# Sums of squares of the key and query pieces 4 to 11 made by ScalarE instead of GpSimd and VectorE

## The chip, the core and the metric

One core of a Trainium2 chip runs the whole program. The metric is the device time of one execution in microseconds (us). Engines are named as in the profile: PE is TensorE's matmul (PEld its weight load), DVE is VectorE, ACT is ScalarE, POOL is GpSimd, SP is SyncE.

## What is computed

Two residual layers over x of shape (4, 256, 256), with a context of shape (4, 256, 128). Layer 0 has a selective state-space mixer and a quantised feed-forward; layer 1 has cross attention with 16 heads of 128 columns and a routed feed-forward of 8 experts. The change lies in the cross attention, whose queries and keys are scaled by their root mean square:

```python
def rmsnorm(x, g, eps=EPS):
    var = jnp.mean(jnp.square(x), axis=-1, keepdims=True)
    return x * jax.lax.rsqrt(var + eps) * g
...
    q = (hidden_states @ Wq).reshape(B, Sq, H, D)
    k = (encoder_hidden_states @ Wk).reshape(B, Skv, H, D)
...
    q = rmsnorm(q, gq)
    k = rmsnorm(k, gk)
    scores = jnp.einsum('bqhd,bkhd->bhqk', q, k) * scale
    attn = jax.nn.softmax(scores, axis=-1)
```

## The kernel before

**Order of the work.** Every engine runs one fixed list of steps. A planner writes the lists: each step (name, number) has a due time, from the table `AT` and, for the steps around the start of the attention, from the hand-written `FIRST_ORDER`; `in_order` sorts each engine's steps by due time and emits them. So a step that waits holds everything behind it on its engine. Engines meet through counting semaphores.

**Pieces.** The projections of keys and queries come in 64 pieces, 16 for each of the four sequences: piece p makes 128 tokens of four heads (128 x 512 numbers), p % 4 being 0 or 1 for keys and 2 or 3 for queries. A piece passes through these steps:

- PE, `piece` (L668): three or six matmuls (L489) into PSUM bank 6, once that bank is free. The bank is freed by the semaphore `raw_done`.
- ACT, `piece` (L1069): for p below 4 four activations (Square with an accumulator, L1082), one for each head, read the PSUM bank and leave the sums of squares in `rr`; then, for every p, a copy of the bank to `praw[p % 4]` in SBUF (L1085), which raises `raw_done`.
- POOL, `square` (L1746), for p of 4 and up: squares `praw` into `psq` (L1752).
- DVE, `piece_stats` (L1454), for p of 4 and up: sums `psq` for each head (L1461); for every p: the mean plus epsilon (L1464).
- POOL, `piece_pow` (L1754): power of -0.5 (L1763), and for keys the product with `praw` (L1767).
- PE, `piece_T` (L688): four transposes into bank 7 (L695); DVE (ACT for p below 4) copies them out (L1481 for keys, L1483 for queries).

**Heads.** 64 heads follow, interleaved with the pieces: `scores` on PE (L707), the row maximum on DVE (`head_max`: L1489, then the scaling L1494), the exponentials on ACT (`softmax`, L1092), the reciprocal on DVE (L1499), the normalisation on POOL (L1772), transposes on PE (L719) copied out by ACT (L1100), values on PE (L732), copied out by DVE (L1505), and the output projection on PE (L743).

**Neighbours of pieces 4 to 11.** Pieces 0 and 1, and 2 and 3, are made while the state-space scan is still running (its steps: L1320 on DVE, L980 on ACT, L1707 on POOL). Pieces 4 to 11 are made at the start of the attention, together with the quantised feed-forward of sequence 1: `f_up` on ACT is two Gelu activations from PSUM banks 6 and 7 (L1042) and one from SBUF (L1047), `f_square` (L1051) a Square with an accumulator, all with another activation table than the exponentials, so a table load stands on each side. On DVE there are `f_peak` (L1393), `f_scale` (L1360 to L1363), `f_scale2` (L1367, L1368, L1403) and `f_round` (L1408, L1409); on POOL `wq_low` (L1717) makes the low part of the query weights, needed by PE from piece 10 on.

The lists around this place, as `in_order` makes them (number behind the name; unchanged by the change):

- ACT: scores0 piece4 scores1 piece5 piece6 piece7 piece8 scores2 f_up2 probs_T0 piece9 f_square2 scores3 probs_T1 piece10 scores4 f_up3 probs_T2 piece11 f_square3 scores5 probs_T3 piece12.
- DVE: head_max1 x1(3) piece4 piece5 piece_T4 f_xqT1 piece6 scores1 piece_T5 piece7 head_max2 piece_T6 piece8 scores2 head_max3 piece_T7 piece9 scores3 f_peak2 values0 head_max4 piece_T8 piece10 f_scale2 scores4 values1 head_max5 piece_T9 piece11 f_scale2(2) scores5 f_peak3 f_round2 values2 head_max6. (`scores` on DVE is the reciprocal.)
- POOL: scores0 piece4 piece_pow4 piece5 piece_pow5 piece6 piece_pow6 piece7 piece8 piece_pow7 wq_lo4 scores1 piece_pow8 piece9 wq_lo5 scores2 piece_pow9 piece10 f_peak2 wq_lo6 scores3 piece_pow10 piece11 wq_lo7 scores4 piece_pow11 piece12. (`scores` on POOL is the normalisation, `piece` the square.)
- PE: piece7 piece_T5 piece8 scores2 piece_T6 probs_T0 f_up2 piece9 scores3 piece_T7 probs_T1 values0 piece10 scores4 piece_T8 probs_T2 f_up3 project_out0 values1 piece11 scores5 piece_T9 probs_T3 project_out1 values2 piece12 scores6 piece_T10 probs_T4 project_out2 f_hT2.

Of the kernel before, what the change touches and what calls it, by code (L numbers as in the profile page):

```python
# [20 lines left out]
ACT = mybir.ActivationFunctionType  # L21
AX = mybir.AxisListType

P = 128
# [84 lines left out]


def squares_by_act(p):
    return p < 4


def before_heads(pos):
# [130 lines left out]
def build(nc, d):  # L246
    with ExitStack() as ctx:
# [6 lines left out]
        ps = ctx.enter_context(nc.psum_tensor("ps", [P, 8, 512], F32))  # L254
# [113 lines left out]
        praw = [work[:, 512 * i:512 * i + 512] for i in range(4)]  # L368
        psq = [work[:, 2048 + 512 * i:2560 + 512 * i] for i in range(2)]
# [31 lines left out]
        s = {}  # L401
# [500 lines left out]
        def _(act):  # L902
# [166 lines left out]
            def piece(p):  # L1069
                act.wait_ge(s["piece_done"], p + 1)  # L1070
                if p >= 4:
                    act.wait_ge(s["pT_done"], p - 3)
                    act.wait_ge(s["psq_done"], p - 3)
                if p == 0:
                    act.wait_ge(s["G_done"], H // 2)
                if p == 2:
                    act.wait_ge(s["fhq"], 2)
                if squares_by_act(p):
                    if p == 0:
                        act.wait_ge(s["dcorr"], 8)  # L1080
                    for a in range(GRP):
                        last = act.activation(psq[p % 2][:, a * P:a * P + P], ps[:, 6, a * P:a * P + P], ACT.Square,  # L1082
                                              accum_out=rr[:, p % 4, a:a + 1])
                    last.then_inc(s["psq_done"], 1)
                act.copy(praw[p % 4], ps[:, 6, :]).then_inc(s["raw_done"], 1)  # L1085

            def softmax(n):
                act.wait_ge(s["hmax"], 2 * n + 2)
# [81 lines left out]
            def piece_evac(p):  # L1170
# [10 lines left out]
                else:  # L1181
                    act.copy(dst, src).then_inc(s["pT_evac"], 1)

            mine = dict(f_xqT=f_xqT, f_hT=f_hT, piece_T=piece_evac, abs=soft_abs, expm=soft_exp, onep=soft_1p, relu=soft_relu, ln=soft_ln, hi=soft_hi, B=B_out, C=C_out, exp=decay,
                        ucopy=u_copy, quant=quantise, wk_hi=wk_high, wq_hi=wq_high,
                        c_lnT=c_lnT, piece=piece, scores=softmax, probs_T=PT_half, f_up=f_up, f_square=f_square, G=value_out, a_lnT=a_lnT,
                        m_route=m_route, z_route=m_route, z_table=z_table, w_split=w_split, s_silu=s_silu, s_hid=s_hid)
            in_order("act", mine)
# [16 lines left out]
        def _(dve):  # L1205
# [248 lines left out]
            def piece_stats(p):  # L1454
                dve.wait_ge(s["psq_done"], p + 1)
                if p >= 4:
                    dve.wait_ge(s["prv_done"], p - 3)
                if squares_by_act(p):
                    dve.sem_inc(s["prs"], 1)
                else:  # L1460
                    dve.tensor_reduce(rr[:, p % 4, :], psq[p % 2].rearrange("p (a c) -> p a c", a=GRP), AX.X, ALU.add  # L1461
                                      ).then_inc(s["prs"], 1)
                    dve.wait_ge(s["prs"], 2 * p + 1)
                dve.tensor_scalar(rr[:, p % 4, :], rr[:, p % 4, :], 1.0 / P, EPS, ALU.mult, ALU.add).then_inc(s["prs"], 1)  # L1464

            def piece_evac(p):
# [169 lines left out]
            def b_hT_out(k):  # L1636
                dve.wait_ge(s["hidT_done"], AHEAD + k + 1)
                if k >= 2:
                    dve.wait_ge(s["down_done"], AHEAD + k - 1)
                dve.tensor_copy(bh[k % 2], ps[0:F2, 4 + k % 2, 0:DM]).then_inc(s["hid_lo"], 1)  # L1640

            mine = dict(corr=soft_corr, less=soft_less, delta=soft_delta, du=soft_du, lo=soft_lo, dbu=dbu, scan=scan, y_out=y_out, y_gate=y_gate, x1=x1, c_stat=c_ln, c_xn=c_xn, c_lnT=c_lnT, piece=piece_stats, head_max=head_max, scores=head_recip, piece_T=piece_evac, values=U_out,
                        project_out=y_ready, f_stat=f_stat, f_norm=f_norm, f_quant=f_quant, f_xqT=f_xqT, f_peak=f_peak,
                        f_scale=f_scale, f_scale2=f_scale2, f_round=f_round, f_hT=f_hT, f_down=f_down, a_stat=a_ln, a_xn=a_xn, a_lnT=a_lnT,
# [32 lines left out]
        def _(pool):  # L1677
# [68 lines left out]
            def square(p):  # L1746
                if squares_by_act(p):
                    return
                pool.wait_ge(s["raw_done"], p + 1)
                if p >= 2:  # L1750
                    pool.wait_ge(s["prs"], 2 * (p - 2) + 1)
                pool.tensor_tensor(psq[p % 2], praw[p % 4], praw[p % 4], ALU.mult).then_inc(s["psq_done"], 1)  # L1752

            def piece_pow(p):  # L1754
                G_, kind = divmod(p, 4)
                pool.wait_ge(s["prs"], 2 * p + 2)
                if kind >= 2:
                    if G_ >= RING:
                        pool.wait_ge(s["exps"], 2 * GRP * (G_ - RING + 1))
                    dst = rq[:, G_ % RING, :, kind - 2]  # L1760
                else:
                    dst = rv[:, p % 4, :]
                pool.tensor_tensor(dst, rr[:, p % 4, :], nhalf[:, 0:GRP], ALU.pow).then_inc(s["prv_done"], 1)  # L1763
                if kind < 2:
                    pool.wait_ge(s["prv_done"], p + 1)
                    pr = praw[p % 4].rearrange("p (a c) -> p a c", a=GRP)
                    pool.tensor_tensor(pr, pr, rv[:, p % 4, :].unsqueeze(2).to_broadcast([P, GRP, P]), ALU.mult  # L1767
                                       ).then_inc(s["pnorm"], 1)
# [29 lines left out]
            def store(k):  # L1798
# [3 lines left out]
                                        ).then_inc(s[f"stored{k % NYB}"], 16)  # L1802

            mine = dict(hc=times_c, pool_dbu=dbu, wk_lo=wk_low, wq_lo=wq_low, c_stat=c_ln, piece=square, piece_pow=piece_pow, scores=normalise, f_stat=f_stat, f_norm=f_norm2, f_peak=f_chain,
                        a_stat=a_ln, m_stat=m_ln, m_xn=m_copy, m_scatter=m_scatter, z_stat=m_ln, z_xn=m_copy, z_scatter=m_scatter, w_low=w_low)
            in_order("pool", mine)
# [60 lines left out]
```

## Time and profile before

| | us |
|---|---|
| median of 3 runs | 669.12 |
| the three runs | 669.09, 669.12, 672.43 |
| the profiled execution | 672.38 |
| its span in the trace | 670.5 |
| busy: PE / DVE / POOL / ACT | 571.7 / 486.4 / 425.1 / 358.0 |
| granted TensorE clock, mean share of full speed | 0.951 |

The profiled execution is one execution and has its own time, 3.26 us above the median. Its span leaves 1.9 us outside the trace. The busy figures are totals over the span; an engine that is busy 85% of the span may still wait for another one in a given stage. Views used below: the page's parts; the chain of waits that ended last; the timeline of one engine (start, duration, engine, line, operation, output<-input, count, and in brackets how long the engine stood idle before it and what released it); the table of stretches; and the view of one source line.

### The profile page before, as it was taken

Reading aid. Unit: us, or ns where it says so; the run is one execution under the profiler, and the core shown is the slowest. Engines: PE = TensorE matmul, PEld = TensorE weight load, DVE = VectorE, ACT = ScalarE, POOL = GpSimd, SP = SyncE. Lnnn points to the kernel's source line nnn. Section 1 sums busy time; section 2 is a strip of 40 time slices with the busy share of each in tenths; the row PEclk is TensorE's granted clock in tenths of the full one; section 3 lists DMA queues with packets and bytes.
Section 4 is the critical chain, followed back from the end, with each engine's and each line's share of the span. In section 5 each row is a group of like instructions: output and inputs, shape, how many; then the busy total and the mean of one; then the engine's idle time right before and its main releaser. Section 6 shows DMA issues by size and latency. Waiting matters only on the chain.

```text
span 670.5 us, 9544 instructions
## 1 busy us (share of the span) xinstructions
PE 571.7 (85%) x2690; PEld 429.6 (64%) x2690; DVE 486.4 (73%) x1078; ACT 358.0 (53%) x799; POOL 425.1 (63%) x416
## 2 busy tenths in 40 slices
PE   5779778866695788999998979989999998889993
PEld 3444434533353577777777868878887886669982
DVE  4688889979897478786898867987667753534435
ACT  2987876676262483447743458534554457224430
POOL 1087879677394876667766957768876857404440
PEclk9988899987798798999999989999999999989997
DMA  8796011000001000000000000042000220035124
GB/s 293 280 355 206 0 63 57 7 0 1 0 0 32 0 1 0 1 1 1 0 1 9 25 1 1 1 168 74 9 1 1 86 57 1 32 99 148 64 78 166
DMA packets 12922, 38.93 MB, mean 58 GB/s; under 512 B 2720, under 2 KB 9248, under 8 KB 11016
## 3 DMA queue, kind: packets, MB, share of 16 engines
q1 hardware_dynamic: 11000, 33.21, 14.7%
q0 software_dynamic: 1872, 5.12, 2.2%
q8 instruction: 23, 0.38, 0.2%
q14 instruction: 27, 0.22, 0.1%
HBM read 32.15 MB, written 15.51 MB: 71 GB/s over the span
## 4 chain that ended last, share of the span: by engine, by line
PE 39%; DVE 16%; issue 6%; POOL 4%; ACT 3%; SPq 1%; DMA 1%; DVEq 0%; POOLq 0%; ACTq 0%
PE ps L489 9%; PE ps L707 6%; PE ps L732 5%; PE ps L743 4%; DVE hs L1489 3%; PE ps L865 3%; PE ps L719 2%; PE ps L779 2%; PE ps L695 2%; DVE rr L1461 2%; DVE x L1660 1%; DVE stage L1481 1%; ACT work L1092 1%; PE ps L821 1%; DVE stage L1483 1%
## 5 line engine op out<-in xcount | busy, mean ns | idle before, releaser
L1092 ACT ACTIVATE work<-ps,hs,rq 128x256 f32<-128x256 f32 x128 | 71.1, 560 | 112.4 <-DVE hs L1494 112.3
L1707 POOL TENSOR_TENSOR work<-work,bcz 128x512 f32<-128x512 f32 x64 | 81.9, 1288 | 21.7 <-DVE work L1320 21.6
L562 PE MATMUL ps<-work,nwin 128*128 128x512 f32 x128 | 72.7, 652 | 13.2 <-DVE stage L1326 7.1
L1752 POOL TENSOR_TENSOR work<-work 128x512 f32<-128x512 f32 x60 | 62.4, 1040 | 28.4 <-ACT work L1085 27.9
L1489 DVE TENSOR_REDUCE hs<-ps 128x2 f32<-128x512 f32 x64 | 44.0, 688 | 43.4 <-PE ps L707 43.3
L1772 POOL TENSOR_TENSOR work<-work,hs 128x512 f32<-128x512 f32 x64 | 66.7, 1042 | 11.8 <-DVE hs L1499 11.8
L743 PE MATMUL ps<-G,work 128*128 128x256 f32 x256 | 67.3, 386 | 4.1 <-DVE work L1505 4.0
L1085 ACT COPY work<-ps 128x512 f32<-128x512 f32 x64 | 37.7, 589 | 57.1 <-PE ps L489 57.0
L732 PE MATMUL ps<-work,ctxn 128*128 128x256 f32 x256 | 67.6, 387 | 0.0
L707 PE MATMUL ps<-stage 128*128 128x256 f32 x256 | 66.5, 383 | 0.4 <-DVE work L1320 0.4
L489 PE MATMUL ps<-rA,xT 128*128 128x512 f32 x192 | 57.5, 437 | 7.1 <-DVE x L1419 3.2
L707 PEld LDWEIGHTS ps<-stage 128*128 128x128 f32 x256 | 48.7, 191 | 10.0 <-issue 1.2
L585 PE MATMUL ps<-rA,sel 128*128 128x512 f32 x64 | 49.4, 772 | 4.3 <-DVE work L1320 4.2
L1320 DVE TENSOR_TENSOR_SCAN work<-ps,work 128x512 f32<-128x512 f32 x43 | 51.8, 1210 | 1.1 <-ACT ps L980 0.8
L732 PEld LDWEIGHTS ps<-work,ctxn 128*128 128x128 f32 x256 | 47.8, 192 | 6.0
L1763 POOL TENSOR_TENSOR rv<-rr,nhalf 128x4 f32<-128x4 f32 x32 | 33.5, 1045 | 27.0 <-DVE rr L1464 26.6
L743 PEld LDWEIGHTS ps<-G,work 128*128 128x128 f32 x256 | 44.4, 193 | 9.2 <-DVE work L1505 5.3
L980 ACT ACTIVATE ps<-ps,nacol 128x510 f32<-128x510 f32 x64 | 42.7, 670 | 13.7 <-PE ps L585 13.5
L489 PEld LDWEIGHTS ps<-rA,xT 128*128 128x128 f32 x192 | 37.0, 197 | 18.3 <-DVE x L1419 4.0
L1763 POOL TENSOR_TENSOR rq<-rr,nhalf 128x4 f32<-128x4 f32 x32 | 33.8, 1058 | 20.9 <-DVE rr L1464 20.1
L580 PE MATMUL ps<-rA,sel 128*128 128x512 f32 x64 | 32.5, 508 | 16.6 <-DVE work L1310 6.8
L1461 DVE TENSOR_REDUCE rr<-work 128x4 f32<-128x512 f32 x60 | 40.5, 676 | 7.0 <-POOL work L1752 6.8
(271 smaller groups left out, 1391.8 us busy)
## 6 DMA issues: line engine op xcount, KB each, us to landing
slots<-in_fill SPq DMA_DIRECT2D x8, 1028.0 KB, 18.9
eraw<-in_gu SPq DMA_DIRECT2D x1, 2816.0 KB
stage<-in_w SPq DMA_DIRECT2D x2, 1024.0 KB, 10.0
G<-in_Wo SPq DMA_DIRECT2D x1, 2048.0 KB, 13.0
eraw<-by_slot SPq DMA_DIRECT2D x2, 1024.0 KB, 6.0
G<-slots SPq DMA_DIRECT2D x13, 128.5 KB, 2.6
work<-slots SPq DMA_DIRECT2D x10, 128.5 KB, 2.1
sraw<-in_sh SPq DMA_DIRECT2D x1, 1088.0 KB
```

Of the source, the lines that this page charges most:

```text
L489: last = pe.matmul(out, a, r, start=(n == 0), stop=(n == len(terms) - 1))
L562: pe.matmul(ps[:, Y_BANK, :], nwin[:, P - CH - CH * jj:2 * P - CH - CH * jj], hC[n % HC], start=(jj == 0), stop=(jj == JT - 1)).then_inc(s ...
L707: last = pe.matmul(ps[:, n % 2, qt * S:qt * S + S], qT[:, G_ % RING, a, qt * P:qt * P + P], kT[:, G_ % RING, a, :], start=True, stop=True)
L732: last = pe.matmul(ps[:, 4, 0:S], ctxn[:, 2 * b + kt, :], PT[n % 3][:, kt, :], start=(kt == 0), stop=(kt == 1))
L743: last = pe.matmul(ps[:, 5, qt * DM:qt * DM + DM], Us[n % 3][:, qt * P:qt * P + P], G[:, h, :], start=(h == 0 and qt == 0), stop=(h == H - ...
L1092: act.activation(Pb[n % 4][:, qt, :], ps[:, n % 2, qt * S:qt * S + S], ACT.Exp, bias=hs[:, n % 4, 2 + qt:3 + qt], scale=rq[:, (n // GRP) % ...
L1461: dve.tensor_reduce(rr[:, p % 4, :], psq[p % 2].rearrange("p (a c) -> p a c", a=GRP), AX.X, ALU.add).then_inc(s["prs"], 1)
L1489: dve.tensor_reduce(hs[:, n % 4, 0:2], ps[:, n % 2, :].rearrange("p (a k) -> p a k", a=2), AX.X, ALU.max).then_inc(s["hmax"], 1)
L1707: pool.tensor_tensor(hC[n % HC], hb[n % HB], Cs[hf], ALU.mult).then_inc(s["hc_done"], 1)
L1752: pool.tensor_tensor(psq[p % 2], praw[p % 4], praw[p % 4], ALU.mult).then_inc(s["psq_done"], 1)
L1763: pool.tensor_tensor(dst, rr[:, p % 4, :], nhalf[:, 0:GRP], ALU.pow).then_inc(s["prv_done"], 1)
L1772: pool.tensor_tensor(Pb[n % 4], Pb[n % 4], hs[:, n % 4, 6:8].unsqueeze(2).to_broadcast([P, 2, S]), ALU.mult).then_inc(s["pnorm_done"], 1)
```

## The change

For p below 12, not 4, ScalarE makes the sums of squares. In ScalarE's step the copy of the bank to SBUF now comes first (for pieces 0 to 3 too), and the four squares read `praw` in SBUF after a wait for that copy. For pieces 4 to 11 GpSimd's square and VectorE's sum fall away. The counts on the semaphore `prs` are rewritten to match; the power step of a key piece now also waits for `raw_done`, since the sums of squares no longer imply it, and ScalarE waits for the power step four pieces back before it overwrites `rr`.

```diff
 def squares_by_act(p):
-    return p < 4
+    return p < 12
+
+
+def sums_done(p):
+
+    return sum(1 if squares_by_act(q) else 2 for q in range(p + 1))
...
                 if p == 2:
                     act.wait_ge(s["fhq"], 2)
+                act.copy(praw[p % 4], ps[:, 6, :]).then_inc(s["raw_done"], 1)
                 if squares_by_act(p):
                     if p == 0:
                         act.wait_ge(s["dcorr"], 8)
+                    if p >= 4:
+                        act.wait_ge(s["prv_done"], p - 3)
+                    act.wait_ge(s["raw_done"], p + 1)
                     for a in range(GRP):
-                        last = act.activation(psq[p % 2][:, a * P:a * P + P], ps[:, 6, a * P:a * P + P], ACT.Square,
+                        last = act.activation(psq[p % 2][:, a * P:a * P + P], praw[p % 4][:, a * P:a * P + P], ACT.Square,
                                               accum_out=rr[:, p % 4, a:a + 1])
                     last.then_inc(s["psq_done"], 1)
-                act.copy(praw[p % 4], ps[:, 6, :]).then_inc(s["raw_done"], 1)
...
-                if squares_by_act(p):
-                    dve.sem_inc(s["prs"], 1)
-                else:
+                if not squares_by_act(p):
                     dve.tensor_reduce(rr[:, p % 4, :], psq[p % 2].rearrange("p (a c) -> p a c", a=GRP), AX.X, ALU.add
                                       ).then_inc(s["prs"], 1)
-                    dve.wait_ge(s["prs"], 2 * p + 1)
+                    dve.wait_ge(s["prs"], sums_done(p - 1) + 1)
...
                 if p >= 2:
-                    pool.wait_ge(s["prs"], 2 * (p - 2) + 1)
+                    pool.wait_ge(s["prs"], sums_done(p - 3) + 1)
                 pool.tensor_tensor(psq[p % 2], praw[p % 4], praw[p % 4], ALU.mult).then_inc(s["psq_done"], 1)
...
-                pool.wait_ge(s["prs"], 2 * p + 2)
+                pool.wait_ge(s["prs"], sums_done(p))
+                if kind < 2:
+                    pool.wait_ge(s["raw_done"], p + 1)
```

## Rows read from the trace of the kernel before

**Rows 1.** The page: part 1 (busy times) and part 4 (chain by engine).

```profile
PE 571.7 (85%) x2690; PEld 429.6 (64%) x2690; DVE 486.4 (73%) x1078; ACT 358.0 (53%) x799; POOL 425.1 (63%) x416
...
PE 39%; DVE 16%; issue 6%; POOL 4%; ACT 3%; SPq 1%; DMA 1%; DVEq 0%; POOLq 0%; ACTq 0%
```

**Rows 2.** Stretches: length, busy us (count) by engine, granted clock, DMA share, GB/s.

```profile
217.30:225.50 8.20, 7.24 (x22) 5.50 (x23) 2.95 (x7) 0.76 (x2) 6.04 (x7) 0.50 0.00 0
...
255.50:259.30 3.80, 3.68 (x17) 2.75 (x17) 3.26 (x9) 1.68 (x5) 2.02 (x3) 0.60 0.00 0
...
280.00:560.00 280.00, 263.64 (x1450) 221.99 (x1451) 212.30 (x568) 149.13 (x370) 206.23 (x209) 0.99 0.08 26
```

**Rows 3.** Source lines L1752 and L1461: duration of one, ns (min/median/max).

```profile
L1752 POOL TENSOR_TENSOR work<-work x60: 1029/1040/1042, 214.0 to 531.8; 128x512 f32<-128x512 f32 x60
...
L1461 DVE TENSOR_REDUCE rr<-work x60: 667/674/689, 216.1 to 533.4; 128x4 f32<-128x512 f32 x60
```

**Rows 4.** ACT's timeline: piece 2, first square and the copy behind four.

```profile
187.24 0.28 ACT L1082 ACTIVATE work<-ps 128x128 f32<-128x128 f32 x1 [1.66 <-PE ps L489]
...
188.26 0.60 ACT L1085 COPY work<-ps 128x512 f32<-128x512 f32 x1
```

**Rows 5.** Timelines of DVE and POOL at piece 3's mean.

```profile
194.20 1.30 DVE L1464 TENSOR_SCALAR rr<-rr 128x4 f32<-128x4 f32 x1 [0.37 <-ACT work L1082]
...
194.20 2.52 POOL L1707 TENSOR_TENSOR work<-work,bcz 128x512 f32<-128x512 f32 x2
```

**Rows 6.** PE's timeline: scores2, and project_out2 behind values2.

```profile
226.77 1.02 PE L707 MATMUL ps<-stage 128*128 128x256 f32 x4
...
255.50 1.36 PE L743 MATMUL ps<-G,work 128*128 128x256 f32 x4 [2.33 <-DVE work L1505]
```

**Rows 7.** DVE's timeline, heads 2 to 5.

```profile
228.61 0.68 DVE L1489 TENSOR_REDUCE hs<-ps 128x2 f32<-128x512 f32 x1
229.32 0.16 DVE L1494 SCALAR_TENSOR_TENSOR hs<-hs,rq 128x2 f32<-128x2 f32 x1
...
239.01 0.16 DVE L1499 RECIPROCAL hs<-hs 128x2 f32<-128x2 f32 x1
...
241.37 0.94 DVE L1494 SCALAR_TENSOR_TENSOR hs<-hs,rq 128x2 f32<-128x2 f32 x1
...
252.07 0.17 DVE L1499 RECIPROCAL hs<-hs 128x2 f32<-128x2 f32 x1
...
255.03 0.42 DVE L1505 COPY work<-ps 128x256 f32<-128x256 f32 x1
```

**Rows 8.** POOL's timeline: piece_pow7, wq_lo4, and the square of piece 10.

```profile
228.77 1.01 POOL L1763 TENSOR_TENSOR rq<-rr,nhalf 128x4 f32<-128x4 f32 x1
229.75 1.28 POOL L1717 TENSOR_TENSOR rA<-cstage,rA 128x512 fp32r<-128x512 f32 x1
...
241.26 1.04 POOL L1752 TENSOR_TENSOR work<-work 128x512 f32<-128x512 f32 x1
```

**Rows 9.** ACT's timeline, heads 2, 3 and 5, pieces 7, 9 and 11.

```profile
225.33 0.59 ACT L1085 COPY work<-ps 128x512 f32<-128x512 f32 x1 [4.45 <-PE ps L489]
...
229.51 0.56 ACT L1092 ACTIVATE work<-ps,hs,rq 128x256 f32<-128x256 f32 x1 [1.96 <-DVE hs L1494]
...
234.75 0.59 ACT L1085 COPY work<-ps 128x512 f32<-128x512 f32 x1
235.23 1.07 ACT L1051 ACTIVATE bcz<-bcz 128x1024 f32<-128x1024 f32 x1
...
237.74 0.57 ACT L1092 ACTIVATE work<-ps,hs,rq 128x256 f32<-128x256 f32 x1
...
247.60 0.59 ACT L1085 COPY work<-ps 128x512 f32<-128x512 f32 x1
248.07 1.07 ACT L1051 ACTIVATE bcz<-bcz 128x1024 f32<-128x1024 f32 x1
...
250.55 0.57 ACT L1092 ACTIVATE work<-ps,hs,rq 128x256 f32<-128x256 f32 x1
```

## The prediction

> **What bounds the kernel now.** I read the page first: PE is busy 85% of the span and has the largest part of the chain that ended last, 39%, against 4% for POOL and 3% for ACT [rows 1]. The table of stretches says where that holds: from 280 to 560 us PE is busy 263.64 of 280 us at a granted clock of 0.99 [rows 2]. A delay that reaches PE before that stretch is therefore not made up in it, and a gain is kept; what matters is when PE gets through the changed stage, 207 to 257 us. There the timelines show another picture: PE stands idle 2.33 us before project_out2, released by DVE's copy of values2 (L1505) [rows 6]. So the end of this stage is set by the lists of ACT and DVE, and the question is at what time values2 is copied, now 255.03 [rows 7].
>
> **What is removed.** Eight squares of 1.04 us on POOL and eight sums of 0.67 us on DVE [rows 3]: 8.3 and 5.4 us of busy time. Between copy and mean a piece now pays at least 1.04 + 0.67 = 1.71 us, and POOL's queue on top.
>
> **What is added.** Four squares a piece on ACT. Piece 2 shows four from PSUM with their accumulator reads: first square 187.24, copy behind them 188.26, so 1.02 us [rows 4]. No row has this square from SBUF. Bounds: a 512-column copy (0.59 us) against a 128-column square (0.28 us), both from PSUM, gives 0.81 ns a column as an estimate; f_square's 1024 columns from SBUF take 1.07 us [rows 4, 9], which leaves 0.24 us beside the columns, so 0.34 us for 128 columns, 0.06 more than from PSUM: at most 1.27 us for four. Below, the columns alone are 0.4 us. The row nearest is the one that differs only in its source, and I take 1.02 us. Before the squares ACT must wait for its own copy: a copy lasts 0.59 us, but the next instruction now starts 0.48 us after it began (234.75 to 235.23) [rows 9], so the wait adds 0.11 us, about 0.14 with the passing of the semaphore. Sum: +1.16 us of ACT for each of pieces 4 to 11, +9.3 us in all, and the sums of squares stand about 1.76 us after the copy began (0.59, 0.02, 1.02, and the tail of the last accumulator read, about 0.13).
>
> The Trainium skill (VectorE: DVE Perf Modes, section on the TRN2 errata) gives ScalarE 224 cycles plus columns from SBUF against 172 from PSUM. This speaks against the new source: 52 cycles at 1.2 GHz, 0.04 us a square, so by it, as an estimate, the sum would be 0.35 us larger for the two pieces that matter. No row here has the pair that would show it.
>
> **Pieces 0 to 3: nothing.** The copy goes ahead of the squares, so bank 6 comes free about 1 us earlier and the sums some 0.7 us later. Only DVE's mean of piece 3 waits for them now (idle 0.37 us) [rows 5]. It starts at 194.20 and lasts 1.30 us, until 195.50, when POOL's product that began with it (two in 2.52 us) is through [rows 5]; starting at 194.9, it should be held to the same end. If it is not held so, this costs up to 0.6 us of DVE; I take 0, and 0 to 0.6 for the range. The earlier bank is not used: PE has the next projection later in its list.
>
> **Pieces 4 to 8, until 232 us.** ACT has idle time there (4.45 and 1.96 us in front of the copy of piece 7 and scores2) [rows 9], which covers these squares. DVE and POOL get shorter by their round trips. But PE works through pieces 6 and 7 at a granted clock of 0.50, the lower level (1.2 GHz), busy 7.24 of 8.20 us from 217.3 to 225.5 [rows 2]; it is a second path, as late as the one through POOL, and cannot be shortened. So what is won is only from scores2 on: its matmuls end at 227.79 [rows 6], while DVE takes the maximum at 228.61 [rows 7], since the sum of piece 7 stood before it. That is 0.8 us.
>
> I don't book it. After the maximum comes the scaling L1494, and it is held by a POOL product that began before it: L1494 takes 0.16 us at 229.32 but 0.94 us at 241.37, until the square of 241.26 + 1.04 = 242.30 is done [rows 7, 8]. Piece 7's power step now runs 228.77 to 229.78 with wq_lo4 behind it, 1.28 us [rows 8]. After the change its sums stand at 225.33 + 1.76 = 227.1 [rows 9], the power step runs about 227.4 to 228.4, and wq_lo4 about 228.4 to 229.7. The scaling, due at 227.8 + 0.7 = 228.5, falls just inside and ends near 229.7, where it now ends at 229.48: scores2 +0.2 us, not -0.8. The margin is 0.1 us, so both ends stay: -0.8 to +0.2.
>
> **Piece 9.** On ACT the copy (234.75) is followed at once by f_square2 (235.23), a table load, and scores3 (237.74), with no idle in these rows [rows 9]. Here the squares have no cover: scores3 comes 0.2 + 1.16 = 1.4 us later, and DVE's reciprocal of head 3, which now starts at 239.01 right when the exponentials are done [rows 7], goes to about 240.4. Behind that reciprocal DVE has f_peak2, values0 and the maximum and scaling of head 4. The sum of piece 9 that falls away (0.67 us) lies ahead of the wait and gives nothing. The scaling of head 4, held until 242.31 today [rows 7], loses the square that held it and ends at about 241.4 + 1.4 + 0.2 = 243.0: +0.7 us.
>
> **Piece 11.** scores4, f_up3 and the copy of piece 11 follow that scaling, +0.7. Then again copy (247.60), f_square3 (248.07), table load, scores5 (250.55) without a gap [rows 9]: +0.7 + 1.16 = 1.86. DVE's reciprocal of head 5 is at 252.07 [rows 7]; the exponentials, two of 0.56 us with their accumulator reads, end about 251.76, so 0.3 us are slack: +1.5 us. f_peak3, f_round2 and values2 follow on DVE, and PE's project_out2 with them: +1.5 us. The gap of 2.33 us on PE grows to some 3.8.
>
> **Sum.** From piece 12 on the steps are as before, all later by +1.5 us, and PE keeps that. On the profiled execution's own time this is 672.38 + 1.5 = 673.9. That execution is 3.26 us above the median of the three; the change is put on the median: 669.12 + 1.5 = **670.6 us**. A measurement of this kernel can tell about 0.5% (3.3 us) from no change, so my forecast is "no change", with a lean to slower.
>
> **Rivals.**
> - *Slower, by PE's clock.* Behind the gap of 2.33 us PE runs at a granted clock of 0.60 from 255.5 to 259.3, with 3.68 us busy [rows 2]; at 0.99 it would need 3.68 x 0.60 / 0.99 = 2.23 us, so such a spell costs about 1.5 us. It decides at the two waits that grow: DVE's for the exponentials of heads 3 and 5. If PE's clock falls for one spell more behind each, 1.5 + 2 x 1.5 = +4.5 us: 673.6 us. For it: PE's gaps grow there. Against it: the one gap is already followed by a slow spell, and the other grows to little more than it is.
> - *Faster, by relief of DVE and POOL.* If ACT's squares find cover after all, 0.8 us at scores2, 0.67 for the sum in front of scores3's reciprocal, 0.94 - 0.16 = 0.78 us at the held scaling of head 4 and 0.67 at piece 11 come off the path: 2.9 us, 666.2 us. For it: these rows are all there. Against it: pieces 9 and 11 stand on ACT ahead of table load and exponentials, without idle time.
> - *The port.* The hold of L1494 may sit at more places than the ones I took. If each of the eight squares that go had held DVE's path for the 0.78 us seen once [rows 7, 8], the time would fall by 6.2 us, net of my +1.5 by 4.7: 664.4 us. For it: the hold is plain in the rows. Against it: the sum L1461 is never held (667 to 689 ns in all 60 [rows 3]), nor is the reciprocal, and few of DVE's waits lie on the path. The Trainium skill (SBUF — State Buffer) states such a lock on the port pair that VectorE and GpSimd share, for the whole instruction; the trace agrees at L1494, 0.94 us against 0.16.
> - *It doesn't do what it says*: I find no such case; the copy needs bank 6 as before and the squares fit the tables in force, since f_square is a Square next to Gelu and piece 2's squares stand next to exponentials.
>
> **How the numbers follow.** Forecast 0.53; its own range by the ends above (scores2 1.0 us better, the mean of piece 3 +0.6, the squares of two pieces -1.2 to +0.5) is 668.4 to 671.7. Faster by relief 0.25, of which a fifth beyond 3.3 us; the port 0.05; slower by the clock 0.17, nearly all of it beyond 3.3 us once the spread of single runs (3.3 us between 669.1 and 672.4) is added. Faster by over 0.5%: 0.25 x 0.2 + 0.05 = 0.10; slower: 0.16; the rest, 0.74, within. The range reaches from the relief's 666.2 to the clock's 673.6, and leaves out the port and the tail of the clock.
>
> **What would show it.** Right: scores3's exponentials on ACT start about 1.4 us later, with the squares of piece 9 right before f_square2; values2 is copied about 1.5 us later; the scaling of head 2 lasts about 1.2 us; no slow spell more than before. Wrong: values2 copied before 255.0 us, the four squares off 1.0 us, or a difference that arises after 260 us.

## The result and the profile after

The median of 22 runs is 673.50 us (670.94 to 678.60), against 671.09 us (668.18 to 674.66) for 22 runs of the kernel before: ratio 1.0039, 95% interval 1.0022 to 1.0056. The change makes the kernel about 2.6 us slower. The time lies in the predicted range, just inside its upper end of 673.6, and within the 0.5% that the prediction called "no change"; but 22 runs a side resolve less than 0.5%, and no change is outside the interval. Of the 2.9 us between the forecast of 670.6 and 673.50, 2.0 are the kernel before itself, whose median of three runs was 669.12 and of 22 runs is 671.09. The profiled execution took 673.71 us, its span is 671.9 us.

The page of the changed kernel, parts 1 and 4, to set beside [rows 1]:

```profile
PE 570.7 (85%) x2690; PEld 429.0 (64%) x2690; DVE 477.2 (71%) x1070; ACT 368.2 (55%) x863; POOL 417.2 (62%) x408
...
PE 44%; DVE 14%; issue 5%; ACT 5%; POOL 2%; DVEq 0%; ACTq 0%; POOLq 0%
```

ACT is 10.2 us busier, DVE 9.2 and POOL 7.9 us less busy. The work has moved as the diff says, and the time went up: 17 us of relief on two engines bought nothing.

**Where the time arises.** Single runs of either kernel spread over 6 to 8 us, so whole spans compare badly. ACT's copies of consecutive pieces make a better ruler: in two executions of the changed kernel (rows "changed" and e1 of the table below) the steps between them agree to 0.01 us. ACT's copies of pieces 8, 10, 12 and 13 in the kernel before (9 and 11 stand in [rows 9]):

```profile
226.97 0.59 ACT L1085 COPY work<-ps 128x512 f32<-128x512 f32 x1 [1.05 <-PE ps L489]
...
239.51 0.59 ACT L1085 COPY work<-ps 128x512 f32<-128x512 f32 x1
...
252.12 0.60 ACT L1085 COPY work<-ps 128x512 f32<-128x512 f32 x1
260.54 0.59 ACT L1085 COPY work<-ps 128x512 f32<-128x512 f32 x1 [2.59 <-PE ps L489]
```

And ACT's timeline of the changed kernel: the copies of pieces 8 to 13, with the first square, f_square and exponentials behind pieces 9 and 11:

```profile
224.80 0.56 ACT L1083 COPY work<-ps 128x512 f32<-128x512 f32 x1
...
232.70 0.59 ACT L1083 COPY work<-ps 128x512 f32<-128x512 f32 x1
233.38 0.31 ACT L1091 ACTIVATE work<-work 128x128 f32<-128x128 f32 x1
...
234.57 1.04 ACT L1056 ACTIVATE bcz<-bcz 128x1024 f32<-128x1024 f32 x1
...
237.01 0.56 ACT L1100 ACTIVATE work<-ps,hs,rq 128x256 f32<-128x256 f32 x1
...
238.58 0.60 ACT L1083 COPY work<-ps 128x512 f32<-128x512 f32 x1
...
246.06 0.59 ACT L1083 COPY work<-ps 128x512 f32<-128x512 f32 x1
...
247.92 1.04 ACT L1056 ACTIVATE bcz<-bcz 128x1024 f32<-128x1024 f32 x1
...
250.37 0.56 ACT L1100 ACTIVATE work<-ps,hs,rq 128x256 f32<-128x256 f32 x1
...
251.93 0.60 ACT L1083 COPY work<-ps 128x512 f32<-128x512 f32 x1
261.23 0.58 ACT L1083 COPY work<-ps 128x512 f32<-128x512 f32 x1 [3.47 <-PE ps L494]
```

The differences of such starts, for every kernel profiled in this study (us; "clock" is the granted clock over the step from copy 12 to copy 13; the ratio is of the times, against runs of the kernel before that were measured beside it):

| kernel | 8 to 9 | 9 to 10 | 10 to 11 | 11 to 12 | 12 to 13 | clock | sum | ratio |
|---|---|---|---|---|---|---|---|---|
| before | 7.78 | 4.76 | 8.09 | 4.52 | 8.42 | 0.80 | 33.57 | |
| changed | 7.90 | 5.88 | 7.48 | 5.87 | 9.30 | 0.63 | 36.43 | 1.0039 |
| e1 changed, again | 7.91 | 5.88 | 7.48 | 5.88 | 9.29 | 0.63 | 36.44 | 1.0065 |
| e2 all but 9, 11 | 7.91 | 4.76 | 7.30 | 4.52 | 8.70 | 0.80 | 33.19 | 0.9982 |
| e3 only 9, 11 | 8.80 | 5.88 | 7.48 | 5.88 | 8.71 | 0.80 | 36.75 | 1.0041 |
| e4 only the copy first | 7.80 | 4.76 | 8.09 | 4.51 | 8.34 | 0.80 | 33.50 | 0.9996 |
| e5 changed, PE fed | 7.91 | 5.88 | 7.48 | 5.87 | 7.13 | 1.00 | 34.27 | 1.0013 |
| e6 squares late | 7.91 | 5.69 | 7.08 | 5.70 | 7.90 | 0.78 | 34.28 | 0.9998 |
| e7 wq_low early | 7.06 | 5.87 | 8.43 | 5.87 | 9.44 | 0.64 | 36.67 | 1.0004 |
| e8 squares twice | 7.91 | 7.19 | 7.49 | 7.19 | 8.28 | 0.79 | 38.06 | 1.0100 |
| e9 = e6 + e7 | 7.08 | 5.69 | 7.08 | 5.69 | 8.33 | 0.80 | 33.87 | 0.9997 |
| e10 = e9, PE fed | 7.06 | 5.69 | 7.08 | 5.69 | 5.50 | 1.00 | 31.02 | 0.9945 |
| e11 before, PE fed | 7.79 | 5.93 | 7.03 | 4.52 | 7.13 | 1.00 | 32.40 | 1.0005 |
| e12 = e2 + e7, PE fed | 7.05 | 4.76 | 7.31 | 4.51 | 7.14 | 1.00 | 30.77 | 0.9950 |

From copy 8 to copy 12 the changed kernel is 1.98 us later (+0.12, +1.12, -0.61, +1.35). The step to copy 13 adds 0.88 us. From there both keep the same pace up to copy 20 (38.85 us each); what differs further on is said under "The account".

DVE's and POOL's timelines of the changed kernel show the waits, to set beside [rows 7, 8]:

```profile
226.16 1.27 DVE L1500 SCALAR_TENSOR_TENSOR hs<-hs,rq 128x2 f32<-128x2 f32 x1
...
238.25 0.17 DVE L1505 RECIPROCAL hs<-hs 128x2 f32<-128x2 f32 x1 [2.75 <-ACT work L1100]
...
240.62 0.16 DVE L1500 SCALAR_TENSOR_TENSOR hs<-hs,rq 128x2 f32<-128x2 f32 x1
...
251.67 0.17 DVE L1505 RECIPROCAL hs<-hs 128x2 f32<-128x2 f32 x1 [2.92 <-ACT work L1100]
...
252.99 1.21 DVE L1416 TENSOR_SCALAR bcz<-bcz,q 128x1024 f32<-128x1024 f32 x1
...
254.84 0.42 DVE L1511 COPY work<-ps 128x256 f32<-128x256 f32 x1
...
226.15 1.26 POOL L1723 TENSOR_TENSOR rA<-cstage,rA 128x512 fp32r<-128x512 f32 x1
...
252.61 1.04 POOL L1758 TENSOR_TENSOR work<-work 128x512 f32<-128x512 f32 x1 [3.25 <-ACT work L1083]
```

The two reciprocals, which stood without idle time in [rows 7], now wait 2.75 and 2.92 us for ACT's exponentials. The scaling of head 2 starts 0.01 us behind wq_lo4 and is held for its whole length; that of head 4 is free (0.16 us for 0.94), with no square of piece 10 left to hold it.

PE's timeline of the changed kernel behind values2, beside [rows 6]:

```profile
255.31 2.08 PE L748 MATMUL ps<-G,work 128*128 128x256 f32 x4 [3.67 <-DVE work L1511]
257.18 1.06 PE L635 MATMUL ps<-identb,bcz 128*128 128x128 bf16 x8
258.03 2.02 PE L737 MATMUL ps<-work,ctxn 128*128 128x256 f32 x4
```

Four matmuls of project_out2 take 2.08 us where they took 1.36. Stretches from copy 12 to copy 13, before and then after (columns as in [rows 2]):

```profile
252.12:260.54 8.42, 5.96 (x29) 4.56 (x28) 7.75 (x17) 2.27 (x7) 5.78 (x6) 0.80 0.00 0
```

```profile
251.93:261.23 9.30, 5.92 (x20) 4.77 (x21) 7.44 (x16) 2.28 (x8) 5.26 (x5) 0.63 0.00 0
```

The granted clock of this step falls from 0.80 to 0.63 of full speed: TensorE spends more of it at the lower level, 1.2 GHz.

### The profile page after: what moved, and what is told of

Its sections match the earlier page's. It is cut to its first block, busy times and chain, and to the rows that moved or that the text cites. A ratio compares the mean times of both kernels' runs of the same rounds, so it can differ in the third digit from the quotient of the medians.

```text
span 671.9 us, 9621 instructions
## 1 busy us (share of the span) xinstructions
PE 570.7 (85%) x2690; PEld 429.0 (64%) x2690; DVE 477.2 (71%) x1070; ACT 368.2 (55%) x863; POOL 417.2 (62%) x408
## 4 chain that ended last, share of the span: by engine, by line
PE 44%; DVE 14%; issue 5%; ACT 5%; POOL 2%; DVEq 0%; ACTq 0%; POOLq 0%
PE ps L494 11%; PE ps L712 6%; PE ps L737 6%; PE ps L748 5%; PE ps L870 3%; PE ps L784 3%; DVE hs L1495 3%; PE ps L724 2%; PE ps L700 2%; PE ps L826 2%; ACT work L1100 1%; DVE x L1666 1%; DVE stage L1487 1%; DVE rr L1467 1%; ACT bcz L1047 1%
## 5 line engine op out<-in xcount | busy, mean ns | idle before, releaser
L1758 POOL TENSOR_TENSOR work<-work 128x512 f32<-128x512 f32 x52 | 54.0, 1039 | 28.8 <-ACT work L1083 28.5
L590 PE MATMUL ps<-rA,sel 128*128 128x512 f32 x64 | 47.9, 749 | 5.7 <-DVE work L1328 5.7
L585 PE MATMUL ps<-rA,sel 128*128 128x512 f32 x64 | 32.2, 502 | 16.1 <-DVE work L1318 7.2
L700 PE MATMUL ps<-ident,work 128*128 128x128 f32 x256 | 39.5, 278 | 4.2 <-DVE stage L1487 3.8
```

The source lines that it names most:

```text
L700: last = pe.transpose(ps[:, 7, a * P:a * P + P], praw[p % 4][:, a * P:a * P + P], ident[:, :])
```

## The experiments

**The same again, and parts.** Four kernels: the changed kernel; the squares of pieces 4 to 8 and 10 alone on ACT (the kernel's `squares_by_act` as below, with a semaphore of its own for ACT's sums); those of 9 and 11 alone; and only the new order of copy and squares.

```diff
 def squares_by_act(p):
-    return p < 12
+    return p < 12 and p not in (9, 11)      # e2
+    return p < 4 or p in (9, 11)            # e3
+    return p < 4                            # e4
```

> The changed kernel once more, beside the kernel before, as the yardstick for the three that follow. Theory (ACT's list: the squares of pieces 9 and 11 stand ahead of the table load and the exponentials, +1.5 us, and the longer idle time of PE lengthens its slow spell behind project_out2, about +0.9): ratio to before about 1.004. In the trace: DVE's reciprocals of heads 3 and 5 each wait 2.5 to 3 us for ACT, PE stands idle 3.5 to 4 us before project_out2. Rival (the copy ahead of the squares, or the new source): the same ratio, so this run does not tell them apart.

> The change for pieces 4 to 8 and 10 alone; pieces 9 and 11 go back to GpSimd's square and VectorE's sum (ScalarE's squares count on a semaphore of their own). Theory: the two waits on ACT are gone, PE's idle time before project_out2 is 2.3 us or less, and the time is at or below before: 0.997 to 1.000. Rival (it is the eight pieces as such, or the copy first): 1.003 or more.

> The change for pieces 9 and 11 alone, pieces 4 to 8 and 10 on GpSimd and VectorE. Theory: all of the loss is here, 1.004 to 1.006, a little more than in the whole change, since what DVE and POOL win at pieces 4 to 8 is missing. Rival: 1.001 or less.

> Only the order for pieces 0 to 3: the copy of the bank ahead of the squares, which read SBUF; pieces 4 to 11 as before. Theory: 1.000 within 0.2%, DVE's mean of piece 3 held by POOL to the same end as before or at most 0.6 us later. Rival (the scan's stage pays for the later sums): 1.002 to 1.004.

Measured: e1 1.0065 (1.0040 to 1.0090); e2 0.9982 (0.9955 to 1.0010); e3 1.0041 (1.0014 to 1.0067); e4 0.9996 (0.9970 to 1.0022). DVE's timeline of e2 at the reciprocals of heads 3 and 5, and of e3 at the same:

```profile
235.68 0.16 DVE L1512 RECIPROCAL hs<-hs 128x2 f32<-128x2 f32 x1
...
247.96 0.17 DVE L1512 RECIPROCAL hs<-hs 128x2 f32<-128x2 f32 x1
```

```profile
238.10 0.17 DVE L1512 RECIPROCAL hs<-hs 128x2 f32<-128x2 f32 x1 [2.52 <-ACT work L1106]
...
251.53 0.17 DVE L1512 RECIPROCAL hs<-hs 128x2 f32<-128x2 f32 x1 [2.93 <-ACT work L1106]
```

The two waits come and go with pieces 9 and 11 alone, and with them the 1.12 and 1.36 us in the steps 9 to 10 and 11 to 12. The other six pieces cost nothing that can be measured and take 0.79 us out of the step 10 to 11 (8.09 to 7.30): the scaling of head 4 takes 0.16 us there, for 0.94 in [rows 7]. In e3 it takes 0.16 us too, though POOL still squares piece 10: without piece 9, POOL is through with that square at 240.14, and the scaling starts at 240.47. The long step 8 to 9 of e3 (8.80 us) lies ahead of piece 9; its clock is 0.81 against 0.85 before, and 0.70 in the step behind it. Whether e3 loses more than the whole change, as expected, can't be told from 1.0041. The new order costs nothing that can be measured. The intervals of e1 and of the first comparison share 1.0040 to 1.0056, 2.7 to 3.8 us.

**The squares of 9 and 11 twice.** The four squares and the wait for them are issued once more ahead of the real ones; the output is the same, ACT has the work of both.

```diff
+                    if p in (9, 11):
+                        for a in range(GRP):
+                            last = act.activation(psq[...], praw[p % 4][...], ACT.Square, accum_out=rr[...])
+                        last.then_inc(s["psq_first"], 1)
+                        act.wait_ge(s["psq_first"], (p - 7) // 2)
```

> The changed kernel with the four squares of pieces 9 and 11 done twice, the second time behind a wait for the first: about 1.2 us more of ACT at each of the two places, the same results. Theory (both stand on the path): values2 on DVE comes 2.2 to 2.6 us later than in the changed kernel, ratio to before 1.008 to 1.011. Rival (only one of the two counts, or there is slack): less than half of that.

Measured, with six runs: 1.0100 (1.0060 to 1.0139). ACT's timeline puts the second set 1.31 us behind the first (235.73 and 237.04), and the steps 9 to 10 and 11 to 12 grow by 1.31 and 1.32 us over the changed kernel's: at this place the path takes over all that ACT is given. Behind a longer gap the clock of the step 12 to 13 was better here (0.79), so that the sum grows by only 1.63 us. PE's timeline, project_out2:

```profile
260.29 2.03 PE L748 MATMUL ps<-G,work 128*128 128x256 f32 x4 [5.00 <-DVE work L1517]
```

**The same squares at another place in ACT's list.** They run behind the exponentials and the copy of the probabilities, right ahead of the next piece's copy; DVE's means and POOL's power steps of the two pieces follow them. (`MOVES` takes a step out of an engine's list and puts it in again ahead of the other one named.)

```diff
+MOVES = {'act': [(('sq', 9), ('piece', 10)), (('sq', 11), ('piece', 12))],
+         'dve': [(('piece', 9), ('piece', 10)), (('piece', 11), ('piece', 12))],
+         'pool': [(('piece_pow', 9), ('piece_pow', 10)), (('piece_pow', 11), ('piece_pow', 12))]}
...
+                if p not in (9, 11):
+                    square(p)
+
+            def square(p):
```

> The changed kernel with the same squares on ScalarE, but those of pieces 9 and 11 later in its list: behind scores3 and probs_T1, and behind scores5 and probs_T3, where it stands idle; their mean on VectorE and their power step on GpSimd move behind with them. No work is added or taken away. Theory (it is the place in ACT's list, ahead of f_square, table load and exponentials): the two waits of DVE for ACT vanish, PE's idle time before project_out2 is 2.4 us or less, ratio to before 0.994 to 0.999. Rival (ACT is slower as such with 32 squares more, or squares from SBUF get in the way of other engines): 1.003 or more.

Measured: 0.9998 (0.9970 to 1.0027). DVE's timeline: the reciprocals' waits shrink to 1.36 and 1.67 us.

```profile
239.96 0.17 DVE L1517 RECIPROCAL hs<-hs 128x2 f32<-128x2 f32 x1 [1.36 <-ACT work L1112]
...
252.81 0.17 DVE L1517 RECIPROCAL hs<-hs 128x2 f32<-128x2 f32 x1 [1.67 <-ACT work L1112]
```

On the ruler most of the loss is gone (34.28 us, against 36.43 changed and 33.57 before) without any less work on ACT. DVE's and POOL's steps of the two pieces moved as well; but e8, which added work to ACT alone, shows that the squares ahead of the exponentials lie on the path. So it was their place. The waits that are left are no delay: from copy 9 to the reciprocal it is 4.18 us, before 4.26; DVE merely comes to it earlier. But nothing is gained on the kernel before: copy to copy, ACT still needs 5.69 and 5.70 us where it needed 4.76 and 4.52, and its list is full. From copy 8 to copy 12 it is busy 25.29 of 26.38 us, before 20.62 of 25.15:

```profile
227.87:254.25 26.38, 21.34 (x105) 16.39 (x103) 12.59 (x32) 25.29 (x73) 15.62 (x15) 0.94 0.00 1
```

**The held scaling.** On POOL, wq_lo4 goes ahead of the power step of piece 6, and the normalisation of head 1 ahead of that of piece 7.

```diff
+MOVES = {'pool': [(('wq_lo', 4), ('piece_pow', 6)), (('scores', 1), ('piece_pow', 7))]}
```

> The changed kernel with two steps of GpSimd earlier in its list: the low part of the query weights number 4 ahead of the power step of piece 6, the normalisation of head 1 ahead of that of piece 7, so that no GpSimd product runs when VectorE scales head 2. Theory (the scaling is held by a GpSimd product that began before it): it takes 0.2 us instead of 1.27, and scores2 comes 1.0 us earlier; ACT's list still stands in the way behind it, so that most of this is kept, ratio 0.001 to 0.002 below the changed kernel's. Rival (the 1.27 us are the scaling's own, or the wait is for something else): still about 1.2 us.

Measured: 1.0004 (0.9976 to 1.0032). DVE's timeline, scaling of head 2:

```profile
229.60 0.16 DVE L1508 SCALAR_TENSOR_TENSOR hs<-hs,rq 128x2 f32<-128x2 f32 x1
```

0.16 us for 1.27, and the step 8 to 9 falls from 7.90 to 7.06. The profiled execution, at 677.17 us the slowest of this kernel's twelve, met the lower clock once more between copies 10 and 11 (0.80 over that step), which hides the gain in its sum. The ratio lies below the changed kernel's 1.0039, but the intervals overlap, so the gain is seen in the step and not in the time. The Trainium skill (SBUF — State Buffer, section "Who interferes with whom") says that a VectorE instruction with two inputs in SBUF and a GpSimd instruction that reads SBUF exclude each other, the first to start holding the port. The trace agrees: 1.27 us with wq_lo4 0.01 us ahead, 0.16 without.

**PE kept busy.** In the changed kernel, ten matmuls of 512 columns are put ahead of project_out2, where PE has nothing to do; their result goes to an idle PSUM bank and is not read. In e11 the same with eight, in the kernel before.

```diff
+                if n == 2:
+                    pe.wait_ge(s["PT_evac"], 4)
+                    for _ in range(10):
+                        pe.matmul(ps[:, 3, :], WkH[:, 0:P], WkH[:, 0:512], start=True, stop=True)
```

> The changed kernel with ten matmuls of 512 columns, whose result nobody reads, on PE in the idle time before project_out2 (they wait for the copy of probs_T3, so that their bank is free). Theory (the longer idle time costs twice: itself, and a longer slow spell of PE behind it): the granted clock from project_out2 to 7 us later is 0.95 or more instead of 0.58, the matmuls there take 2 to 3 us less, and the ratio to before falls by 0.002 to 0.004 against the changed kernel's 1.004 to 1.006. Rival (the clock falls there for another reason, or PE is not what counts there): the clock stays near 0.6, or it rises and the time is as the changed kernel's.

> The kernel before with 8 matmuls ahead of project_out2 whose result nobody reads, nothing else. If the spell behind its gap of 2.33 us costs time too, 0.996 to 0.999 and no slow clock behind project_out2; if the spell is a price of the longer gap of the changed kernel alone, 1.000.

Measured: e5 1.0013 (0.9983 to 1.0044); e11 1.0005 (0.9980 to 1.0030). PE's timeline of e5, and its stretch from copy 12 to copy 13:

```profile
255.61 2.60 PE L745 MATMUL ps<-rK 128*128 128x512 f32 x10 [0.46 <-ACT work L1112]
258.82 1.13 PE L752 MATMUL ps<-G,work 128*128 128x256 f32 x4 [0.62 <-DVE work L1515]
```

```profile
255.44:262.57 7.13, 5.99 (x30) 4.53 (x31) 6.85 (x16) 2.28 (x7) 4.66 (x5) 1.00 0.00 0
```

DVE reaches values2 as late as in the changed kernel, but the clock stays at its upper level, 2.4 GHz, project_out2 takes 1.13 us, and the step 12 to 13 takes 7.13 us: 2.17 less than in the changed kernel. The ratio falls by 0.0026 against 1.0039, as expected, but its interval overlaps the changed kernel's; by itself it wouldn't show this. In e11 the step takes 7.13 us too, 1.29 less than before; but the ratio doesn't show this gain. Its interval (-1.3 to +2.0 us) just reaches it. So the expected 0.996 to 0.999 was missed, and what feeding is worth in the kernel before stays open.

**Together.** Three more kernels: e9 has the edits of e6 and e7; e10 is e9 with seven unread matmuls; e12 is e2 with e7's two moves and eight unread matmuls.

> The changed kernel with two edits together: ScalarE's squares of pieces 9 and 11 put behind the work that VectorE waits for, and GpSimd's wq_lo4 product put ahead of a piece's power. If both prices read so far are right (1.3 us of squares ahead of each exps, 1.1 us of the held scaling) and each is a cost on the path, it gives 0.996 to 0.999 of the kernel before, with the scaling of head 2 at 0.2 us. If ScalarE's own list bounds this stretch whatever the order, it gives 1.000 as either edit alone.

> The same with 7 matmuls ahead of project_out2 whose result nobody reads, so that TensorE isn't idle there. If the slow-clock spell behind that gap costs what the fed run of the changed kernel gave back (about 2 us), 0.993 to 0.997 and a granted clock of 0.95 or more in the 7 us behind project_out2's start; if the spell only moves to another place, the same as the unfed kernel of this call.

> A candidate against both kernels: pieces 4 to 8 and 10 on ScalarE, 9 and 11 left on GpSimd and VectorE, the wq_lo4 product ahead of a piece's power, and 8 matmuls ahead of project_out2 whose result nobody reads. If the terms read so far add (0.9982 for the pieces alone, about 1 us for the scaling, about 1.5 us for the spell), 0.992 to 0.996; if they hide one another, 0.998 as with the pieces alone.

Measured: e9 0.9997 (0.9975 to 1.0019); e10 0.9945 (0.9921 to 0.9970), median 667.58 us; e12 0.9950 (0.9924 to 0.9976), median 666.59 us, against 671.49 us for the kernel before. PE's timelines around project_out2 and the stretches from copy 12 to copy 13, e9:

```profile
256.48 1.13 PE L756 MATMUL ps<-G,work 128*128 128x256 f32 x4 [2.75 <-DVE work L1523]
258.28 1.01 PE L643 MATMUL ps<-identb,bcz 128*128 128x128 bf16 x8 [0.67 <-DVE stage L1501]
259.08 2.02 PE L745 MATMUL ps<-work,ctxn 128*128 128x256 f32 x4
```

```profile
253.85:262.18 8.33, 5.03 (x20) 4.02 (x21) 6.87 (x16) 2.26 (x9) 6.03 (x6) 0.80 0.00 0
```

and e10:

```profile
253.60 1.87 PE L753 MATMUL ps<-rK 128*128 128x512 f32 x7
255.71 1.13 PE L760 MATMUL ps<-G,work 128*128 128x256 f32 x4 [0.24 <-DVE work L1527]
...
257.64 1.08 PE L745 MATMUL ps<-work,ctxn 128*128 128x256 f32 x4
```

```profile
253.97:259.47 5.50, 4.90 (x27) 3.61 (x26) 5.33 (x13) 2.26 (x8) 4.73 (x5) 1.00 0.00 0
```

e9's 0.9997 falls short of its 0.996 to 0.999 (the interval just reaches in): in the time the two edits together show no more than either. On the ruler the move of wq_lo4 does give 0.84 us up to copy 12 (25.54 us, against 26.38 in e6), and the step 12 to 13 takes half of it back (7.90 to 8.33). e10 differs from e9 in the seven matmuls alone, and the two intervals don't meet: 0.0052, some 3.5 us, of which the step 12 to 13 shows 2.83 (8.33 to 5.50). The values of one head (L745) take 2.02 us at the lower clock and 1.08 at the upper. So in e9 the clock, not a list, had become the limit of this step. e12 adds its parts nearly as expected: 0.86 us less than e2 in the step 8 to 9, 1.56 us in the step 12 to 13. e10 and e12 beat the kernel before and the changed kernel.

## Why the prediction was wrong

**What held.** The path was read rightly: DVE's two waits for ACT's exponentials at heads 3 and 5, caused by pieces 9 and 11 alone; nothing that can be measured for pieces 0 to 3 (e4); values2 and project_out2 later, counted from copy 8; the scaling of head 2 held to the end of wq_lo4, 1.27 us where about 1.2 was said; the gap ahead of project_out2 3.67 us where some 3.8 was said. Up to the copy of piece 11 the working gives +0.7 us, and the ruler shows 0.12 + 1.12 - 0.61 = +0.63.

Two of the prediction's signs of being wrong came all the same. values2 is copied at 254.84 us, before 255.0; but the profiled execution is 2.17 us ahead when it reaches copy 8 (224.80 against 226.97), and from copy 8 to values2 it needs 30.04 us, where it needed 28.06. And the four squares take 1.19 us, not 1.02: that is a step that failed, the second below.

**What failed first: the clause that the one gap "is already followed by a slow spell".** With it the clock was costed at nothing in the sum and left to a rival of 0.17. A spell that is there can grow: the granted clock of the step fell from 0.80 to 0.63, +0.88 us, and with the clock at 1.00 the same step takes 7.13 us in both kernels' orders (e5, e11). The rival itself put two added spells of 1.5 us behind the two waits; only one of the places, project_out2, shows more of the lower clock, so its +4.5 us was too much.

**Second, the price of piece 11.** Between copy and f_square the sum had 0.48 + 1.16 = 1.64 us; the trace has 234.57 - 232.70 = 1.87, so a piece costs 1.39 us, not 1.16. Four squares from SBUF take 1.19 us (233.38 to 234.57) against 1.02 from PSUM [rows 4], and the wait for the copy 0.20, not 0.14. The Trainium skill (VectorE: DVE Perf Modes, section on the TRN2 errata) gives ScalarE 224 cycles plus columns from SBUF and 172 from PSUM, as an estimate 0.04 us more a square; the rows agree, 0.298 against 0.255 us apart. The prediction quoted that rule and kept the PSUM row. Then 0.3 us was deducted as slack at DVE's reciprocal. 0.25 of it was there (from copy 11 to the reciprocal 4.47 us before, 5.61 after: +1.14); but behind the reciprocal f_round (L1416) takes 1.21 us, where it took 0.99, and values2 stands +1.35 us against copy 11. The square of piece 12 on POOL starts ahead of f_round in both kernels, 0.60 us before and 0.38 us after the change. Before, DVE and POOL:

```profile
253.39 0.99 DVE L1408 TENSOR_SCALAR bcz<-bcz,q 128x1024 f32<-128x1024 f32 x1
...
252.79 1.04 POOL L1752 TENSOR_TENSOR work<-work 128x512 f32<-128x512 f32 x1
```

So 0.22 us more of the square is left when f_round starts, and f_round lasts 0.22 us longer. (With no such square beside it, it takes 0.75 us in e6.) A delay of 1.14 us became 1.35. Piece 11 was booked at +0.8 and cost 1.35.

**The account.** Predicted +1.5 us. By the ruler +0.63 to copy 11, +1.35 to copy 12, +0.88 by the clock: +2.86 us for this stage. The ratio gives +2.6 (1.5 to 3.8) and in e1 +4.4 (2.7 to 6.0). That the first is so near is in part luck, for the time has terms outside the stage. One of them goes with the code: the step from copy 27 to copy 28 takes 6.94 us in both executions with the lists of the kernel before (before and e11) and 5.80 or 5.81 in the other twelve. In both, DVE stands idle for 0.32 us without a wait that the profile shows. In the kernel before it so comes to a scaling 0.08 us behind a POOL product (338.67) and is held; in the changed kernel it comes there 0.27 us ahead of that product. DVE's timelines, before and after:

```profile
335.61 0.73 DVE L1529 TENSOR_SCALAR work<-x,mv,rstd 128x256 f32<-128x256 f32 x2 [0.32 <-issue]
...
338.75 0.97 DVE L1494 SCALAR_TENSOR_TENSOR hs<-hs,rq 128x2 f32<-128x2 f32 x1
```

```profile
339.11 0.18 DVE L1500 SCALAR_TENSOR_TENSOR hs<-hs,rq 128x2 f32<-128x2 f32 x1
```

By these profiles every ratio but e11's has some -1.1 us in it that no one planned, those of e10 and e12 too; comparisons among these kernels are free of it. Why DVE idles there is not known. The stage and this step together give +1.7 us, inside the first interval and below that of e1, so the account is not closed. Another term goes with the execution: from copy 63 to the end it is 140.6 to 140.8 us in four of them (changed, e1, e7, e9) and 138.9 to 139.4 in the other ten.

**What stays open.** Ahead of copy 8 the changed kernel is faster in its profile: 16.05 us from copy 4 to copy 8 at a granted clock of 0.79, against 17.57 at 0.61 before. The four executions with pieces 4 to 8 on POOL and DVE have 17.57, 17.57, 17.03 and 15.81 us (before, e4, e11, e3), the ten with them on ACT 15.91 to 16.51. The prediction held that PE's path there, at a clock of 0.50, "cannot be shortened"; the step 6 to 7 shows it at 3.75 us and 0.90, for 5.04 us and 0.50 before. Some of the relief that the prediction put at 0 for these pieces may be real. Against it, e3 needs no more than the changed kernel at the same clock (15.81 us at 0.78, 16.05 at 0.79); but e11 needs 17.03 at 0.80, and e3's next step is its long one. No run separates relief and clock. Nor is it settled what makes the spell long. In the kernels not fed the clock of the step is 0.78 to 0.80 after gaps of 2.32 to 2.75 us (before, e2, e4, e6, e9); after gaps of 3.40 to 5.00 us it is 0.63 or 0.64 in three executions (changed, e1, e7) and 0.79 or 0.80 in two (e3, e8). At one and the same gap of 3.69 us it is 0.63 in e1 and 0.80 in e3. The longer gap brings the longer spell often, not always, and what decides it is not known.

## What to carry to other kernels

An engine that is idle for half the span can be full in the one stretch that matters: look for gaps in its list at the very place before giving it work, and put the new work behind what another engine waits for. When a change lengthens a gap of PE, price the granted clock of the stretch behind it as well as the gap; a few unread matmuls in the gap can give that back (e5, e10, e12; in e11 the time shows no gain). To see a change of 0.4%, measure steps between fixed instructions of the trace rather than whole spans, and then look for steps that differ where nothing was meant to change.

## What was not expected of the hardware

The lower clock behind a gap of 2.33 to 2.75 us, short as it is, cost 1.3 us in the kernel before (8.42 to 7.13 in the step) and 2.83 us in e9 (8.33 to 5.50), at the same granted clock of 0.80. DVE is busy 7.75 of the 8.42 us before, 6.87 of the 8.33 in e9; it seems that the same spell costs more, the less else limits the stretch. And the stage repeats to 0.01 us in two executions of the changed kernel, while ACT's copy of piece 4 starts anywhere from 207.60 us (e2) to 212.00 us (e9): outside the steps 8 to 13 the spans of the fourteen executions differ by 6.1 us, and 4.4 are there before the changed stage begins.
